# A state-space layer and a gated MLP on one core: the first layernorm's statistics on VectorE, and a seventh quad weighed in part on GpSimd

## The chip, the core and the metric

The kernel runs on one core of one Trainium2 chip. The core has five engines with queues of their own: TensorE (PE, matmuls; its weight loads are PEld), VectorE (DVE), ScalarE (ACT), GpSimd (POOL) and SyncE (SP, which issues the large DMAs here). They meet at semaphores only. The metric is the device time of one execution in microseconds (us), the median of several runs.

## The reference

For 8 sequences of 512 rows and 128 columns, in float32:

```python
h = x * rsqrt(mean(x * x) + 1e-5) * norm_w
xs, res = split(h @ in_proj_w.T)                    # 256 channels each
u = silu(causal_conv_4_taps(xs) + conv_b)
delta, Bm, Cm = split(u @ x_proj_w.T)               # 64, 16, 16
delta = softplus(delta @ dt_proj_w.T + dt_proj_b)
state = exp(delta * A) * state + (delta * u) * Bm   # a scan over the 512 rows; 256 channels x 16 states
y = sum_n(state * Cm) + u * D
x1 = layernorm(x + (y * silu(res)) @ out_proj_w.T + x)
out = layernorm(x1 + (silu(x1 @ wg.T) * (x1 @ wu.T)) @ wd.T)
```

The layernorms have no weights. The three MLP weights are integers times 1/127.

## The kernel before

One batch is one sequence. Its 256 x 16 = 4096 scans over 512 rows lie on 128 partitions as 32 blocks of 128 x 512, numbered 0 to 31. Four blocks are a **quad**, so a batch has eight quads. For each block ScalarE writes the decay exp(delta * A) into one of three PSUM banks (`exp_decay`, line 817), GpSimd multiplies du and B for a whole quad at once (`multiply`, 1216), and VectorE runs the scan (`scan`, 1442), which reads the decay from PSUM and the product from SBUF.

A finished quad is weighed by C: TensorE spreads C over the partitions (`spread_c`, 473), and VectorE multiplies the states by it (`weigh`, 1452). For the quads in the list `SHARED` (line 272) VectorE does blocks 1 to 3 only, and GpSimd does block 0 (`weigh_first`, 1247). GpSimd's weighing reads C from SBUF, where ScalarE copies it (`hold_c`, 872), and VectorE's `weigh` of such a quad waits for that copy too. Then TensorE sums the states of a quad (`sum_states`, 487 and 489), and VectorE multiplies four summed quads by the silu of res (`combine`, 1460).

While batch k is scanned, two other batches are worked on. Of batch k+1 the inputs are made: x scaled (839), turned (`h`, 509), the convolution as four matmuls per half (`xs0`, `xs1`, 516), `res0`, `res1` (518), their silus (846), `xd` (523), `z0`, `z1` (527), softplus in several steps, `d0`, `d1` and `b0` to `b3` (531 to 541). Of batch k-1 the end is made: `proj` (545, 549) adds 2x and the output product; ScalarE copies it to r1 (896) and makes sums, means and squares (901, 902, 907); GpSimd makes the reciprocal root (1252 to 1256); ScalarE normalises (823); then `gate` and `up` (571), `gate_up` on VectorE (1506), `down` (574, 578), `take_down` (935), and the second layernorm's squares (941).

No scheduler sets the order: each engine's program is written out by hand in `first_batch` (batch 0), `steady_batch` (batches 1 to 6, called middle batches here) and `last_batch` (batch 7). A tail makes the rest of batch 7. The TensorE jobs that are named above share three PSUM banks (`BANK`, line 266); a job waits until the earlier job of its bank has been taken.

SP issues the copies of du and delta over the partitions (`replicate`, 379), 256 KB each, 16 per batch: delta's block 0 of half 0, du's half 0, the rest of delta's half 0, then, after the last decay of the batch, delta's half 1 and du's half 1.

## Time and profile before

| what | us |
|---|---|
| median of 3 runs (519.75 to 520.17) | 519.96 |
| the profiled execution | 520.37 |
| its span, first to last instruction | 518.50 |
| of it: start to the first scan of batch 0 | 32.31 |
| batch 0, first scan to the next batch's first | 59.59 |
| one middle batch, first scan to the next batch's first | 58.37 |
| last batch, first scan to the end of the last weighing | 54.39 |
| VectorE busy in the span | 463.9 (89%) |
| TensorE, ScalarE, GpSimd busy | 441.4, 428.3, 421.4 |

The busy shares are means over stages with different limits, so each stage is read by itself. In a timeline row the columns are: start in us, duration in us, engine, line and operation, output <- input with its shape, count; rows that follow one another without a gap and are alike are merged. What stands in brackets is how long the engine was idle before the row, and what ended the wait. Starts of neighbouring rows can lie closer than a duration, since the end of one instruction overlaps the next.

### The profile page before, as it was taken

To read this page: it belongs to the slowest core of one execution; us is meant where nothing else is said; L and a number is where in the kernel's file an instruction comes from. 1 tells how busy PE (TensorE), PEld (TensorE's weight loads), DVE (VectorE), ACT (ScalarE), POOL (GpSimd) and SP (SyncE) were. 2 spreads that over 40 slices of the span, in tenths; PEclk is the share of its full clock that TensorE was granted. 3 is DMA by queue.
4 is the path that set the end of the run, shared out by engine and by line. 5 is a ranking of instruction groups with operands and counts; after the bars stand their busy time and mean duration, and the time that the engine had idled before them with its cause. 6 is when DMAs were issued, how large, how long until landed. Compare 5 with 4: busy or idle time off the path is not lost.

```text
span 518.5 us, 5660 instructions
## 1 busy us (share of the span) xinstructions
PE 441.4 (85%) x1728; PEld 193.9 (37%) x1728; DVE 463.9 (89%) x426; ACT 428.3 (83%) x819; POOL 421.4 (81%) x201
## 2 busy tenths in 40 slices
PE   7978878979999699978999699978999699658785
PEld 6433222422363135422363135422363135312563
DVE  6789699989998999989998999989898999999953
ACT  3589896799979997999979997999979996797532
POOL 8679899889888887889888897889888887998500
PEclk9999797997999799997999799998999899877998
DMA  8061608300660027500660026500670026400000
GB/s 241 11 121 43 162 8 221 96 1 1 162 160 24 1 48 172 126 0 1 161 166 21 1 48 166 131 0 1 163 162 22 0 47 166 113 14 6 1 21 21
DMA packets 27390, 39.29 MB, mean 76 GB/s; under 512 B 3832, under 2 KB 10072, under 8 KB 27360
## 3 DMA queue, kind: packets, MB, share of 16 engines
q1 hardware_dynamic: 25168, 38.38, 30.5%
q10 hardware_dynamic: 2192, 0.55, 0.5%
q8 instruction: 14, 0.23, 0.2%
q14 instruction: 16, 0.13, 0.1%
HBM read 3.27 MB, written 2.10 MB: 10 GB/s over the span
## 4 chain that ended last, share of the span: by engine, by line
ACT 31%; DVE 28%; PE 24%; issue 13%; DMA 2%; SPq 1%; POOL 1%; POOLq 0%; DVEq 0%; ACTq 0%
DVE state L1442 17%; ACT decay_ps L817 11%; DVE state L1452 6%; PE dense_ps L571 4%; PE dense_ps L578 3%; PE y_ps L489 2%; ACT L817 2%; PE dense_ps L518 2%; ACT squares L907 2%; DVE g L1460 2%; ACT L846 1%; ACT z_abs L854 1%; ACT x L823 1%; PE dense_ps L516 1%; PE y_ps L487 1%
## 5 line engine op out<-in xcount | busy, mean ns | idle before, releaser
L1442 DVE TENSOR_TENSOR_SCAN state<-decay_ps,prod 128x512 f32<-128x512 f32 x256 | 297.3, 1207 | 26.8 <-ACT decay_ps L817 19.9
L1216 POOL TENSOR_TENSOR prod<-du_rep,b_rep 128x2048 f32<-128x2048 f32 x62 | 281.5, 4542 | 17.8 <-DVE state L1442 16.6
L817 ACT ACTIVATE decay_ps<-delta_rep,a_neg 128x512 f32<-128x512 f32 x252 | 165.5, 687 | 18.6 <-DVE state L1442 16.9
L1452 DVE TENSOR_TENSOR state<-state,c_ps 128x1536 f32<-128x1536 f32 (+1 forms) x63 | 117.8, 1869 | 1.7 <-PE c_ps L473 0.4
L489 PE MATMUL y_ps<-state,gather 128*32 128x512 f32 x504 | 78.8, 701 | 8.5 <-POOL state L1247 6.6
L1247 POOL TENSOR_TENSOR state<-state,c_rep 128x512 f32<-128x512 f32 x48 | 61.3, 1277 | 0.5
L516 PE MATMUL dense_ps<-h_t,tap_t 128*128 128x512 f32 x128 | 58.4, 598 | 1.1 <-ACT h_t L891 1.1
L473 PE MATMUL c_ps<-bc,pick 64*128 64x512 f32 x64 | 33.4, 522 | 29.8 <-DVE state L1452 29.8
L473 PEld LDWEIGHTS c_ps<-bc,pick 64*128 64x128 f32 x64 | 12.5, 196 | 71.2 <-DVE state L1452 48.9
L516 PEld LDWEIGHTS dense_ps<-h_t,tap_t 128*128 128x128 f32 x128 | 23.2, 189 | 30.1 <-issue 30.1
L817 ACT ACT_TABLE_LOAD x24 | 30.8, 1283 | 0.4
L1242 POOL TENSOR_TENSOR z_wm<-z_ln,u 128x512 f32<-128x512 f32 x15 | 19.1, 1275 | 13.4 <-ACT z_ln L867 13.4
L571 PE MATMUL dense_ps<-x_t,gate_t 128*128 128x512 f32 x42 | 24.4, 663 | 5.4 <-ACT x_t L926 5.4
L489 PEld LDWEIGHTS y_ps<-state,gather 128*32 128x32 f32 x504 | 11.0, 116 | 42.2 <-issue 33.5
L571 PE MATMUL dense_ps<-x_t,up_t 128*128 128x512 f32 x42 | 22.8, 649 | 0.8 <-DVE g_act L1506 0.6
L876 ACT ACTIVATE b_rep<-dense_ps 128x512 f32<-128x512 f32 x31 | 17.8, 595 | 4.2 <-PE dense_ps L531 4.2
L578 PE MATMUL dense_ps<-down_t,g_act 128*128 128x128 f32 x168 | 19.9, 275 | 0.0
L518 PE MATMUL dense_ps<-h_t,res_t 128*128 128x512 f32 x32 | 18.7, 666 | 0.9 <-ACT u L846 0.9
L578 PEld LDWEIGHTS dense_ps<-down_t,g_act 128*128 128x128 f32 x168 | 19.3, 192 | 0.0
L487 PE MATMUL y_ps<-u,skip_t 128*128 128x512 f32 x32 | 18.2, 652 | 1.2 <-DVE g L1460 1.2
L1329 POOL TENSOR_TENSOR rs<-ve,powm 128x4 f32<-128x4 f32 x2 | 2.0, 1006 | 20.5 <-DVE ve L1482 20.5
L527 PE MATMUL dense_ps<-xd,dt_t 64*128 64x512 f32 x32 | 15.6, 608 | 3.2 <-ACT xd L861 3.1
(212 smaller groups left out, 691.7 us busy)
## 6 DMA issues: line engine op xcount, KB each, us to landing
du_rep<-z_wm SPq DMA_DIRECT2D x64, 256.0 KB, 4.5
delta_rep<-z_ln SPq DMA_DIRECT2D x64, 256.0 KB, 4.6
out_dram<-y_out SPq DMA_DIRECT2D x7, 256.0 KB, 2.2
state<-L_attn_in_proj_w_in ACTq DMA_DIRECT2D x1, 256.0 KB, 3.3
x_all<-L_attn_x_in SPq DMA_DIRECT2D x1, 256.0 KB, 3.8
state<-L_ffn_w_gate_in SPq DMA_DIRECT2D x1, 192.0 KB, 9.3
state<-L_ffn_w_up_in SPq DMA_DIRECT2D x1, 192.0 KB, 3.5
state<-L_ffn_w_down_in SPq DMA_DIRECT2D x1, 192.0 KB, 4.5
```

What stands on the lines that cost most here:

```text
L473: mm(c_ps[:, :], pick[R:, CHUNKS + quad % CHUNKS, :], bc[it.now][R:, :], start=True, stop=True).then_inc(c_ready, 1)
L487: mm(y_ps[:, :], skip_t[:, h, :], u[side][:, h, :], start=True, stop=False)
L489: last = mm(y_ps[DB * c:DB * c + DB, :], gather[:, :], state[quad % 2][:, c, :], start=False, stop=(q == CHUNKS - 1), tile_position=(0, DB ...
L516: last = mm(ps[:, :], tap_t[:, n, j, :], h_t[:, j:j + T], start=(j == 0), stop=(j == TAPS - 1))
L518: last = mm(ps[:, :], res_t[:, n, :], h_t[:, TAPS - 1:], start=True, stop=True)
L571: last = mm(ps[:, :], (gate_t if kind == "gate" else up_t)[:, n, :], x1_t[:, :], start=True, stop=True)
L578: last = mm(ps[:, i * P:(i + 1) * P], g_act[:, b, i * P:(i + 1) * P], down_t[:, b, :], start=False, stop=(b == HID - 1 and i == TILES - 1))
L817: A(decay_ps[n % DECAYS][:, :], decay_ps[n % DECAYS][:, :] if spread_first else delta_rep[:, h, c, :], ACT.Exp, scale=a_neg[:, col:col + 1 ...
L1216: TT(prod[quad % 2][:, :, :], du_rep[:, h, :, :], b, ALU.mult).then_inc(prod_ready, 1)
L1247: TT(state[quad % 2][:, 0, :], state[quad % 2][:, 0, :], c_rep[:, quad % CHUNKS, :], ALU.mult).then_inc(share_ready, 1)
L1442: dve.tensor_tensor_scan(state[n // BLOCKS % 2][:, n % BLOCKS, :], decay_ps[n % DECAYS][:, :], prod[n // BLOCKS % 2][:, n % BLOCKS, :], 0. ...
L1452: TT(state[quad % 2][:, mine, :], state[quad % 2][:, mine, :], c_ps[:, :].unsqueeze(1).broadcast_to([P, BLOCKS - mine.start, T]), ALU.mult ...
```

## The change

The statistics of the first layernorm move. ScalarE copied r1 in four pieces with sums, made two scaled means, and squared the four pieces with sums. Now it copies r1 in one piece, and VectorE makes mean and variance with four `bn_stats` and four `bn_aggr`. GpSimd takes the variance from there, and negates the mean with one more small product. The second layernorm's squares stay on ScalarE.

`SHARED` gains quad 3. VectorE weighs three blocks of it in place of four, GpSimd weighs the first, and ScalarE copies C for it, so that a batch has four such copies.

The hand-written order is another one on each engine, and some jobs have other banks (`up2` bank 1 in place of 0, `proj` 2 in place of 0, `xs1` 0 in place of 2).

```diff
-        SHARED = [0, 1, 2, 4, 5, 6]
+        SHARED = [0, 1, 2, 3, 4, 5, 6]
...
             def take_proj(it):
                 it.wait_full(act, "proj")
-                for i in range(TILES):
-                    last = A(r1[:, i, :], it.ps("proj")[:, i * M:(i + 1) * M], ACT.Copy, accum_out=sum1[:, i:i + 1])
-                it.take(last, "proj")
-
-            def means(it):
-                it.wait_taken(act, "proj")
-                A(nm1[:, :], sum1[:, :], ACT.Copy, scale=-1.0 / M)
-                A(nmq1[:, :], sum1[:, :], ACT.Copy, scale=-ROOT / M).then_inc(mean1_ready, 1)
-
-            def squares1(it):
-                it.wait(act, mean1_ready, 1, -1, 1)
-                for i in range(TILES):
-                    last = A(squares[:, i, :], r1[:, i, :], ACT.Square, scale=ROOT, bias=nmq1[:, i:i + 1],
-                             accum_out=sq1[:, i:i + 1])
-                last.then_inc(sq1_ready, 1)
+                it.take(A(r1[:, :, :], it.ps("proj")[:, :].rearrange("p (i m) -> p i m", m=M), ACT.Copy), "proj")
...
             def norm1(it):
-                it.wait(pool, sq1_ready, 1, -1, 1)
-                TT(ve1[:, :], sq1[:, :], epsm[:, :], ALU.add).then_inc(ve1_ready, 1)
+                it.wait(pool, mv1_ready, 1, -1, 1)
+                TT(ve1[:, :], mv1[:, :, 1], epsm[:, :], ALU.add)
+                TT(nm1[:, :], mv1[:, :, 0], minus[:, :], ALU.mult).then_inc(ve1_ready, 1)
...
+            def stats1(it):
+                it.wait_taken(dve, "proj")
+                for i in range(TILES):
+                    last = dve.bn_stats(st1[:, i, :], r1[:, i, :])
+                last.then_inc(ln1_step, 1)
+
+            def moments1(it):
+                it.wait(dve, ln1_step, 1, -1, 1)
+                for i in range(TILES):
+                    last = dve.bn_aggr(mv1[:, i, :], st1[:, i, :])
+                last.then_inc(mv1_ready, 1)
```

The order of a middle batch changes on each engine; the places that the prediction speaks of follow. The lines of the changed kernel have numbers of their own (the scan is 1443 there, the weighing 1453).

On VectorE, the first two quads of a middle batch: the rows with `decay_ps` are scans, those with `c_ps` weighings, the one with `sres` is combine 1. Before:

```order
L1442 SCALAR_TENSOR_TENSOR state<-decay_ps,prod 128x512
L1460 TENSOR_TENSOR g<-y_ps,sres 128x512
L1442 SCALAR_TENSOR_TENSOR state<-decay_ps,prod 128x512 x3
L1452 TENSOR_TENSOR state<-state,c_ps 128x1536
L1442 SCALAR_TENSOR_TENSOR state<-decay_ps,prod 128x512 x5
L1452 TENSOR_TENSOR state<-state,c_ps 128x1536
L1442 SCALAR_TENSOR_TENSOR state<-decay_ps,prod 128x512 x6
```

After:

```order
L1443 SCALAR_TENSOR_TENSOR state<-decay_ps,prod 128x512 x4
L1461 TENSOR_TENSOR g<-y_ps,sres 128x512
L1453 TENSOR_TENSOR state<-state,c_ps 128x1536
L1443 SCALAR_TENSOR_TENSOR state<-decay_ps,prod 128x512 x4
L1466 BN_STATS st<-r 128x6 x4
L1472 BN_AGGR mv<-st 128x2 x4
L1443 SCALAR_TENSOR_TENSOR state<-decay_ps,prod 128x512
L1453 TENSOR_TENSOR state<-state,c_ps 128x1536
L1443 SCALAR_TENSOR_TENSOR state<-decay_ps,prod 128x512 x5
```

Combine 1 moves from behind scan 0 to behind scan 3, the statistics stand between scans 7 and 8, and weigh 2 comes one scan earlier.

On ScalarE, the middle of the same batch, from the third C copy on (`c_rep` is a C copy, `z_abs` and `z_pos` belong to softplus, `x1` is the normalised row block, `z_e` the exponential of softplus). Before:

```order
L872 ACTIVATE c_rep<-c_ps 128x512
L854 ACTIVATE z_abs<-dense_ps0,dtb 128x512
L855 ACTIVATE z_pos<-dense_ps0,dtb 128x512
L854 ACTIVATE z_abs<-dense_ps2,dtb 128x512
L855 ACTIVATE z_pos<-dense_ps2,dtb 128x512
L823 ACTIVATE x1<-r1,nmr1,rs1 128x128 x4
L817 ACTIVATE decay_ps1<-delta_rep,a_neg 128x512
L913 ACTIVATE z_e<-z_abs 128x1024
L817 ACTIVATE decay_ps2<-delta_rep,a_neg 128x512
```

After:

```order
L864 ACTIVATE z_pos<-dense_ps0,dtb 128x512
L826 ACTIVATE decay_ps0<-delta_rep,a_neg 128x512
L863 ACTIVATE z_abs<-dense_ps2,dtb 128x512
L864 ACTIVATE z_pos<-dense_ps2,dtb 128x512
L881 ACTIVATE c_rep<-c_ps 128x512
L908 ACTIVATE z_e<-z_abs 128x1024
L832 ACTIVATE x1<-r1,nmr1,rs1 128x128 x4
L826 ACTIVATE decay_ps1<-delta_rep,a_neg 128x512
L826 ACTIVATE decay_ps2<-delta_rep,a_neg 128x512
```

Ahead of decay 16 (here into `decay_ps1`) there now stand the fourth C copy and the exponential as well; decays 14 and 15 have moved in between the softplus steps.

On VectorE, the end of a middle batch, from scan 24 on (the row with `g_act` is gate-times-up 2). Before:

```order
L1442 SCALAR_TENSOR_TENSOR state<-decay_ps,prod 128x512 x5
L1506 TENSOR_TENSOR g_act<-g_act,dense_ps 128x512
L1442 SCALAR_TENSOR_TENSOR state<-decay_ps,prod 128x512
L1452 TENSOR_TENSOR state<-state,c_ps 128x1536
L1442 SCALAR_TENSOR_TENSOR state<-decay_ps,prod 128x512 x2
L1452 TENSOR_TENSOR state<-state,c_ps 128x2048
```

After:

```order
L1443 SCALAR_TENSOR_TENSOR state<-decay_ps,prod 128x512 x5
L1453 TENSOR_TENSOR state<-state,c_ps 128x1536
L1443 SCALAR_TENSOR_TENSOR state<-decay_ps,prod 128x512
L1519 TENSOR_TENSOR g_act<-g_act,dense_ps 128x512
L1443 SCALAR_TENSOR_TENSOR state<-decay_ps,prod 128x512 x2
L1453 TENSOR_TENSOR state<-state,c_ps 128x2048
```

Weigh 6 and scan 29 come ahead of gate-times-up 2.

On GpSimd a middle batch now has the weighing of quad q's first block behind the product of quad q+1 or q+2 throughout, the first layernorm's small steps behind the product of quad 3, and the update of du's second half behind the next batch's first product. On TensorE `proj` stands behind `xs0`, the sum of quad 0 ahead of `res0`, and C for quad 6 ahead of `b0`. In the first batch on VectorE weigh 2 stands ahead of scan 12 in place of behind it.

## Rows read from the trace of the kernel before

**Rows 1.** Windows: busy us (instructions) of PE, PEld, DVE, ACT, POOL; clock; DMA.

```profile
208.73:267.10 58.37, 52.20 (x206) 22.00 (x204) 54.40 (x45) 53.20 (x105) 49.93 (x23) 0.94 0.33 79
441.76:496.15 54.39, 40.11 (x185) 18.86 (x186) 53.96 (x47) 41.54 (x85) 41.87 (x19) 0.84 0.12 33
32.31:91.90 59.59, 47.08 (x147) 17.48 (x145) 53.34 (x43) 48.50 (x76) 56.16 (x25) 0.89 0.50 119
```

**Rows 2.** Timeline of VectorE in one middle batch.

```profile
227.50 4.66 DVE L1442 TENSOR_TENSOR_SCAN state<-decay_ps,prod 128x512 f32<-128x512 f32 x4 [1.87 <-ACT decay_ps L817]
...
252.89 5.90 DVE L1442 TENSOR_TENSOR_SCAN state<-decay_ps,prod 128x512 f32<-128x512 f32 x5 [0.31 <-ACT decay_ps L817]
258.71 0.66 DVE L1506 TENSOR_TENSOR g_act<-g_act,dense_ps 128x512 f32<-128x512 f32 x1
...
262.07 2.33 DVE L1442 TENSOR_TENSOR_SCAN state<-decay_ps,prod 128x512 f32<-128x512 f32 x2
```

**Rows 3.** Timeline of TensorE in the same batch.

```profile
212.97 3.60 PE L516 MATMUL dense_ps<-h_t,tap_t 128*128 128x512 f32 x8
216.50 0.49 PE L473 MATMUL c_ps<-bc,pick 64*128 64x512 f32 x1
...
219.83 3.70 PE L516 MATMUL dense_ps<-h_t,tap_t 128*128 128x512 f32 x8
223.70 1.13 PE L518 MATMUL dense_ps<-h_t,res_t 128*128 128x512 f32 x2 [0.16 <-ACT u L846]
...
260.42 2.84 PE L578 MATMUL dense_ps<-down_t,g_act 128*128 128x128 f32 x24
```

**Rows 4.** Timeline of ScalarE in the same batch.

```profile
213.17 0.28 ACT L896 ACTIVATE r<-dense_ps 128x128 f32<-128x128 f32 x1
...
214.19 1.93 ACT L817 ACTIVATE decay_ps<-delta_rep,a_neg 128x512 f32<-128x512 f32 x3
...
217.54 0.19 ACT L901 ACTIVATE nm<-sum 128x4 f32<-128x4 f32 x1
...
217.73 0.57 ACT L872 ACTIVATE c_rep<-c_ps 128x512 f32<-128x512 f32 x1
218.20 0.39 ACT L907 ACTIVATE squares<-r,nmq 128x128 f32<-128x128 f32 x1
...
219.74 1.90 ACT L817 ACTIVATE decay_ps<-delta_rep,a_neg 128x512 f32<-128x512 f32 x3
...
224.86 0.60 ACT L846 ACTIVATE sres<-dense_ps 128x512 f32<-128x512 f32 x1 [0.15 <-PE dense_ps L518]
...
252.11 2.73 ACT L817 ACTIVATE decay_ps<-delta_rep,a_neg 128x512 f32<-128x512 f32 x4
...
263.36 0.60 ACT L935 ACTIVATE y_out<-dense_ps 128x512 f32<-128x512 f32 x1 [2.54 <-PE dense_ps L578]
```

**Rows 5.** Groups by line and shape, whole span: busy us, mean ns, idle before.

```profile
L1216 POOL TENSOR_TENSOR prod<-du_rep,b_rep 128x2048 f32<-128x2048 f32 x62 | 281.5, 4542 | 17.8 <-DVE state L1442 16.6 <-DMA du_rep<-z_wm 1.1
...
L1452 DVE TENSOR_TENSOR state<-state,c_ps 128x1536 f32<-128x1536 f32 x48 | 83.4, 1738 | 0.8 <-ACT c_rep L872 0.3
L1247 POOL TENSOR_TENSOR state<-state,c_rep 128x512 f32<-128x512 f32 x48 | 61.3, 1277 | 0.5
...
L1452 DVE TENSOR_TENSOR state<-state,c_ps 128x2048 f32<-128x2048 f32 x15 | 34.3, 2287 | 0.9 <-PE c_ps L473 0.4
```

**Rows 6.** Timeline of VectorE in the tail: statistics, moments (left out), next step.

```profile
512.42 0.89 DVE L1475 BATCH_NORM_STATS2 st<-dense_ps 128x6 f32<-128x128 f32 x4 [0.87 <-PE dense_ps L628]
...
513.76 0.17 DVE L1482 TENSOR_SCALAR ve<-mv 128x4 f32<-128x4 f32 x1
```

**Rows 7.** Timeline of VectorE in the first batch: scan 12.

```profile
57.16 1.22 DVE L1442 TENSOR_TENSOR_SCAN state<-decay_ps,prod 128x512 f32<-128x512 f32 x1 [4.33 <-POOL prod L1216]
```

**Rows 8.** Timeline of VectorE in the head: one step at two times.

```profile
25.52 0.42 DVE L1401 TENSOR_SCALAR z_wm<-z_e 128x512 f32<-128x512 f32 x1
...
36.94 1.23 DVE L1426 TENSOR_SCALAR z_wm<-z_e 128x512 f32<-128x512 f32 x1
```

More of the change, by code:

```diff
@@ L1555, in steady_batch @@
                 scans(it, 24, 29)
+                weigh(it, 6)
+                scans(it, 29, 30)
                 gate_up(it, 2)
-                scans(it, 29, 30)
-                weigh(it, 6)
                 scans(it, 30, 32)
@@ L1562, in last_batch @@
             def last_batch(it):
[L1563 removed]
+                scans(it, 0, 2)
                 combine(it, 1, -1)
[L1565 removed]
+                scans(it, 2, 5)
                 weigh(it, 0)
[L1567 removed]
+                stats1(it)
+                scans(it, 5, 7)
+                moments1(it)
+                scans(it, 7, 8)
                 weigh(it, 1)
[L1569 removed]
+                scans(it, 8, 14)
                 weigh(it, 2)
[L1571 removed]
+                scans(it, 14, 16)
                 weigh(it, 3)
```

332 lines of the change are left out of this document (171 added, 161 removed).

## The prediction

> **What bounds the kernel now.** I read the windows first, one per stage [rows 1]. A middle batch (there are six, all alike) takes 58.37 us, and VectorE is busy for 54.40 of them; ScalarE comes to 53.20, TensorE to 52.20, GpSimd to 49.93. No engine is full, so the limit is a ring of waits. The last batch is different: VectorE is busy for 53.96 of 54.39 us and is simply the bound. In the first batch GpSimd is busy for 56.16 of 59.59 us and VectorE waits for it once for 4.33 us, until 57.16, for the product of quad 3 [rows 7].
>
> The ring of a middle batch is read from the timelines of VectorE, TensorE and ScalarE side by side [rows 2 to 4], by what stands in brackets. VectorE loses 1.87 us ahead of scan 11, for ScalarE's decay. ScalarE makes that decay only behind the silus, and the last silu starts at 224.86, held for 0.15 us by TensorE: TensorE works without a gap from the first convolution (212.97) through the second (219.83) to the second gate product `res1` (223.70, held 0.16 us by a silu). From 224.86 on ScalarE has no bracket up to the decay of scan 24 at 252.11; that scan starts at 252.89, 0.31 us late for it. Five scans later comes the last gate-times-up product, then TensorE's down projection, and ScalarE waits 2.54 us for it until 263.36. Squares, the scaled x of the next batch and the next decay follow, and the next batch's scan 0 starts, again behind ScalarE, when the 58.37 us are over. So the period runs TensorE (h to res1), ScalarE (silu to decay 24), VectorE (scans 24 on), TensorE (down), ScalarE. Only what shortens a piece of it counts.
>
> **The change, part by part.**
>
> *ScalarE, ahead of the silus.* The four copies with sums take from 213.17 to 214.19, 1.02 us. One copy of the same 512 columns takes 0.60 (the row at 263.36). From 217.54 to 219.74 stand the two small scalings, a C copy (217.73 to 218.20, 0.47) and the squares, so 2.20 - 0.47 = 1.73 us go. ScalarE saves 0.42 + 1.73 = 2.15 us per batch here. But the silus wait for TensorE, which gets no less work: the convolution and the projection change places, their sum stays. The eight matmuls of a convolution take 216.50 - 212.97 = 3.53 us, so without the 0.16 us wait `res1` can start at 219.83 + 3.53 = 223.36 in place of 223.70. Of the 2.15 us, **0.34** reach the ring; the rest becomes a wait of ScalarE for TensorE.
>
> *ScalarE, behind the silus.* Quad 3 is now shared, so its C must be copied for GpSimd: one more C copy, 0.47 us, between the last silu and decay 24, where ScalarE has no free time: **+0.47**. The exponential that moves ahead of decay 16 stays within the same stretch and costs nothing at its end. Nor do the other moves between 224.86 and 252.11: the same steps in another order.
>
> *VectorE.* Four statistics and four moments are added. The tail has the same eight instructions: 512.42 to 513.76, 1.34 us [rows 6]; there they read PSUM, here SBUF, so I keep 1.0 to 1.6. Weighing three blocks of quad 3 in place of four saves 2.287 - 1.738 = 0.55 us [rows 5]. Net +0.8. In a middle batch the cover is the wait ahead of scan 11: 1.87 - 0.34 leaves 1.5 us, and 1.34 fit with 0.2 to spare; the 0.55 comes later, where decay 16 is what scan 16 waits for. So **0** in the middle; without the cover it would be 0.8. In the last batch nothing covers it.
>
> The Trainium skill's page "VectorE: DVE Perf Modes", section "The TRN2 errata — SBUF-src ops pay a fixed extra latency per instruction", lists a smaller fixed cost for SBUF sources than for PSUM sources (58 against 120 cycles); four statistics would by that page be an estimated 0.26 us cheaper than the tail's, and the sum 0.3 us smaller. No run here shows it.
>
> *VectorE, the end of the ring.* Before, gate-times-up 2 follows scan 28 and the whole down projection waits for it, as its bank is that of up 2. Now weigh 6 and scan 29 come first; but up 2 has a bank of its own, so the projection's first two thirds run ahead and only a third is left: 2.84 / 3 = 0.95 us of its 24 matmuls [rows 3]. From scan 24 to ScalarE's copy it was 263.36 - 252.89 = 10.47. Now: five scans, 258.71 - 252.89 = 5.82; the product, the scan and the weighing, which only change places, 262.07 - 258.71 = 3.36 [rows 2]; a third of the matmuls, 0.95; ends and signals, about 0.25: 10.38, **-0.1**. What hides the first two thirds is slack of TensorE, which I find to be about nothing; its loss would cost up to 0.3.
>
> *The two combines.* Combine 1 moves behind scan 3, three scans later; the projection, which waits for it, now stands behind the first convolution, 3.53 us later, so nothing is held. Combine 0 moves behind scan 21. Weigh 4, its sum and the gate and up products on TensorE then end some 0.5 us later. The second gate-times-up product ends about when decay 24 does, so I add **+0.05**.
>
> *GpSimd.* One more weighing, 1.277 us [rows 5], and a small product of about 0.2. In the middle batches it has 58.37 - 49.93 = 8.4 us free. The weighing of quad 2 now stands ahead of the product of quad 4 and waits for ScalarE's third C copy; the product is still 1.4 us early for scan 16. So 0. The update of du's second half slips behind the next batch's first product; its transfer is queued on SP behind four delta transfers that wait for the last decay, so that costs 0 too, and several us if it were needed sooner. The first layernorm's steps now follow the product of quad 3 and find the moments ready.
>
> *First batch.* The same GpSimd work stands ahead of the product of quad 3, so scan 12 stays at 57.16. Weigh 2 now fits into the 4.33 us wait (-1.65); then weigh 3 waits for its new C copy, and the added 1.28 us stands ahead of the product of quad 5. Decay 4 ahead of h's copy may wait a us for its transfer; the wait for the product covers that. I find +0.2 at the end, between -1.3 (all of weigh 2 and nothing given back) and +1.3 (the whole weighing).
>
> *Last batch.* +1.34 - 0.55 for VectorE, +0.4 as weigh 3 waits for the new copy behind the scaled y on ScalarE, +0.1 for the product of quad 3 behind a later layernorm on GpSimd: **+1.3**, with 0.7 to 1.8 as ends. The tail starts from there and moves along.
>
> *Sum.* A middle batch: -0.34 + 0.47 - 0.10 + 0.05 = about +0.1 us, times 6 = +0.6; first +0.2; last +1.3: **+2.1 us**. The profiled execution took 520.37 us (span 518.50), 0.41 more than the median 519.96; on it the sum gives 522.5, on the median **522.1**.
>
> **The rivals.** A measurement of this kernel tells about 0.2%, 1.04 us, from no change. With 1.5 us from the first and last batch, the middle batch decides: x per batch gives 519.96 + 1.5 + 6x.
>
> 1. *The relief reaches the ring* (not slower). If the C copy falls into a wait of ScalarE, or TensorE's run to `res1` ends sooner, x is -0.4 and the time 519.1, no change; below x = -0.42 it is faster. If the whole stretch to decay 24 follows ScalarE, whose tenth decay may not come before scan 7, x is about -0.7 and the time 517.3. For it speak 2.15 us of saved work and the 1.87 us wait that it ends; against it TensorE's unbroken run and the 0.15 us bracket at 224.86.
> 2. *The later products bind.* If combine 0's delay and the thin slack of the projection both show, x is +0.5 and the time 524.5. It decides once the second gate-times-up product ends after decay 24.
> 3. *Statistics held up beside GpSimd.* The same VectorE step, `z_wm<-z_e` over 512 columns, took 0.42 us once and 1.23 us beside a GpSimd product [rows 8]. If one of the eight new instructions waits like that for a whole product (4.542 us [rows 5], less 0.2 of cover), 4.3 x 6 + 4.5 = 30 us are added: 552. Against it: scans and weighings take the same time beside GpSimd throughout, and statistics may need no second path to memory. The Trainium skill states such a rule on "SBUF — State Buffer", section "Who interferes with whom": VectorE and GpSimd share a port pair under an exclusive lock. By that rule the trace's 1.23 us agrees; whether it holds for these instructions no run here shows.
>
> That the change doesn't do what it says I exclude: the order shows the statistics on VectorE and the seventh weighing.
>
> **How the numbers follow.** The forecast (+0.1 a batch, 522.1) 0.45; rival 1 without a measurable change 0.24, as faster 0.18; rival 2 0.08; rival 3 0.05. Slower is 0.45 + 0.08 + 0.05 = 0.58, same 0.24, faster 0.18. The range: 0.35 either way per middle batch (2.1 us) with the first and last batches' ends reaches from 518.4 to 524.7; outside lie rival 3 and the far halves of rivals 1 and 2, about 0.17. The likeliest case's own range is 521.0 to 523.7.
>
> **What would show it.** Right: middle batches of 58.3 to 58.6 us; VectorE busy about 55.2 in them; the wait ahead of scan 11 down to about 0.5 us and a new one of about 0.9 ahead of scan 16; ScalarE waiting for TensorE ahead of the last two silus; the last batch about 55.7 us. Wrong: a period under 58.0 (rival 1), a bracket of TensorE ahead of gate-times-up 1 with scan 24 late (rival 2), statistics of over 1 us each (rival 3), or a first batch off by more than 1.3 us.

## The result, and the profile after

The changed kernel takes 525.47 us (median, 525.30 to 526.72); the kernel before, on the same chip, 519.94. The ratio is 1.011 (95% interval 1.009 to 1.013): slower by about 5.5 us, where +2.1 was forecast. Single runs of one kernel differ here by up to 7 us (519.18 to 526.46 in e13_last_before), so below batches of profiled runs are compared, and medians with their intervals; in the traces TensorE's granted clock falls to its half in other stretches, but that this makes all of the spread is not shown. In the profiled runs the span grows from 518.50 to 523.7 us. Cut at the first scan of each batch, the 5.2 us lie here (the rest of the tail only moves along; the last weighing before is taken to its end at 496.23, not 496.15 as in [rows 1]):

| stage | before | after | difference | forecast |
|---|---|---|---|---|
| first batch | 59.59 | 64.22 | +4.63 | +0.2 |
| six middle batches | 349.86 | 348.26 | -1.60 | +0.6 |
| last batch, to the last weighing | 54.46 | 56.35 | +1.89 | +1.3 |
| wait for TensorE's last sum | 1.90 | 2.19 | +0.29 | 0 |

The windows of the changed kernel, for the first, a middle and the last batch, in the columns of [rows 1]:

```profile
32.37:96.59 64.22, 48.75 (x153) 17.81 (x155) 57.03 (x44) 49.22 (x76) 56.30 (x26) 0.87 0.45 105
212.73:270.91 58.18, 52.58 (x205) 22.48 (x204) 54.83 (x54) 51.64 (x89) 51.23 (x25) 0.91 0.33 78
444.85:501.20 56.35, 45.12 (x208) 25.65 (x209) 54.43 (x55) 39.86 (x68) 43.14 (x21) 0.85 0.12 33
```

In the first batch VectorE's busy time rises by 3.7 us, from 53.34 in [rows 1]. Of its work only `z_pos<-dense_ps` (0.73 us), which stood ahead of scan 0, came into the batch, and one weighing got 0.55 us shorter. VectorE's timeline shows where the rest lies, and the wait that stands in the place of [rows 7]:

```profile
41.75 4.53 DVE L1427 TENSOR_SCALAR z_wm<-z_e 128x512 f32<-128x512 f32 x1
...
51.78 1.73 DVE L1453 TENSOR_TENSOR state<-state,c_ps 128x1536 f32<-128x1536 f32 x1
...
58.84 1.75 DVE L1453 TENSOR_TENSOR state<-state,c_ps 128x1536 f32<-128x1536 f32 x1 [1.97 <-ACT c_rep L881]
61.61 4.57 DVE L1443 TENSOR_TENSOR_SCAN state<-decay_ps,prod 128x512 f32<-128x512 f32 x4 [1.01 <-PE y_ps L487]
```

The step of [rows 8], L1426 before and L1427 now, which the change moved behind the weighing of quad 0, takes 4.53 us in place of 1.23. GpSimd's timeline beside it, with the product of quad 2:

```profile
41.45 4.54 POOL L1213 TENSOR_TENSOR prod<-du_rep,b_rep 128x2048 f32<-128x2048 f32 x1
```

The product ends at 45.99, the step at 46.28. What stood behind it follows on TensorE: the third C broadcast (53.56) waits for weighing 1, the residual products for the broadcast, the products `xd` (58.66) for the silus, and the sum of quad 1 (60.48) stands behind these. Scan 12 waits for this sum. Besides, the first convolution now waits 2.58 us for h, whose copy on ScalarE stands behind decay 4 and that decay's transfer; it takes 5.37 us in place of 3.67, as the granted clock falls to 0.50 (1.2 GHz) behind its start (1.00 up to 39.60, 0.61 as a mean from there to 41.00, 0.50 to 42.00). That is not on this chain, as TensorE still waits 2.49 us for weighing 1 behind it. TensorE's timeline:

```profile
39.60 5.37 PE L514 MATMUL dense_ps<-h_t,tap_t 128*128 128x512 f32 x8 [2.58 <-ACT h_t L900]
...
53.56 0.79 PE L471 MATMUL c_ps<-bc,pick 64*128 64x512 f32 x1 [2.49 <-DVE state L1453]
54.28 3.31 PE L516 MATMUL dense_ps<-h_t,res_t 128*128 128x512 f32 x4
...
58.66 1.88 PE L521 MATMUL dense_ps<-u,xb_t 128*128 128x512 f32 x4
60.48 1.07 PE L487 MATMUL y_ps<-state,gather 128*32 128x512 f32 x8
```

ScalarE's timeline shows the third C copy, for which weighing 2 waits, behind the silu of those products:

```profile
56.40 0.60 ACT L855 ACTIVATE sres<-dense_ps 128x512 f32<-128x512 f32 x1 [1.81 <-PE dense_ps L516]
...
58.12 0.59 ACT L881 ACTIVATE c_rep<-c_ps 128x512 f32<-128x512 f32 x1
```

GpSimd's timeline has the product of quad 3, for which scan 12 waited before:

```profile
52.91 4.52 POOL L1213 TENSOR_TENSOR prod<-du_rep,b_rep 128x2048 f32<-128x2048 f32 x1
```

This product ends at 57.43. Before, scan 12 started 0.13 us behind its end (57.03), so the product alone would let it start at about 57.6. The sum of quad 1 ends at 61.55, weighing 2 at 60.59, and scan 12 starts at 61.61.

A middle batch on VectorE, which answers to [rows 2]:

```profile
224.27 0.84 DVE L1466 BATCH_NORM_STATS2 st<-r 128x6 f32<-128x128 f32 x4
225.15 0.38 DVE L1472 BATCH_NORM_AGGREGATE mv<-st 128x2 f32<-128x6 f32 x4
...
230.93 3.45 DVE L1443 TENSOR_TENSOR_SCAN state<-decay_ps,prod 128x512 f32<-128x512 f32 x3 [0.40 <-ACT decay_ps L826]
...
241.03 2.34 DVE L1443 TENSOR_TENSOR_SCAN state<-decay_ps,prod 128x512 f32<-128x512 f32 x2 [0.96 <-ACT decay_ps L826]
...
256.81 5.68 DVE L1443 TENSOR_TENSOR_SCAN state<-decay_ps,prod 128x512 f32<-128x512 f32 x5 [0.29 <-ACT decay_ps L826]
```

On TensorE, which answers to [rows 3]:

```profile
223.74 3.60 PE L514 MATMUL dense_ps<-h_t,tap_t 128*128 128x512 f32 x8
227.18 1.08 PE L516 MATMUL dense_ps<-h_t,res_t 128*128 128x512 f32 x2
```

On ScalarE, which answers to [rows 4]:

```profile
228.30 0.60 ACT L855 ACTIVATE sres<-dense_ps 128x512 f32<-128x512 f32 x1 [0.15 <-PE dense_ps L516]
...
256.04 2.73 ACT L826 ACTIVATE decay_ps<-delta_rep,a_neg 128x512 f32<-128x512 f32 x4
...
267.17 0.60 ACT L930 ACTIVATE y_out<-dense_ps 128x512 f32<-128x512 f32 x1 [2.22 <-PE dense_ps L576]
```

Measured from scan 0 of the batch (208.73 before, 212.73 after), the ring's pieces are:

| piece | before | after | difference | forecast |
|---|---|---|---|---|
| scan 0 to the last silu | 16.13 | 15.57 | -0.56 | -0.34 |
| last silu to decay 24 | 27.25 | 27.74 | +0.49 | +0.47 |
| scan 24 to ScalarE's copy of the down projection | 10.47 | 10.36 | -0.11 | -0.10 |
| the combine moved behind scan 21 | | | 0 | +0.05 |

The statistics take 1.2 us, the wait ahead of scan 11 has shrunk from 1.87 to 0.40 us, scan 16 waits 0.96. In the last batch VectorE, full before, has four new waits (one of 0.27 us, ahead of scan 12, is not shown), and the tail's first product waits 2.19 us in place of 1.90. TensorE also got more filler matmuls there, 14 in place of 4, whose results nothing reads; no run moves these alone. VectorE's timeline:

```profile
470.56 1.75 DVE L1453 TENSOR_TENSOR state<-state,c_ps 128x1536 f32<-128x1536 f32 x1 [0.63 <-ACT c_rep L881]
...
478.83 1.22 DVE L1443 TENSOR_TENSOR_SCAN state<-decay_ps,prod 128x512 f32<-128x512 f32 x1 [0.25 <-PE y_ps L487]
480.72 0.69 DVE L1519 TENSOR_TENSOR g_act<-g_act,dense_ps 128x512 f32<-128x512 f32 x1 [0.67 <-PE dense_ps L569]
...
503.38 0.69 DVE L1505 TENSOR_TENSOR g<-y_ps,sres 128x512 f32<-128x512 f32 x1 [2.19 <-PE y_ps L599]
```

### The profile page after: what moved, and what is told of

Read it like the earlier page. It is cut to its first block, busy times and chain, and to the rows that moved or that the text cites. A ratio compares the mean times of both kernels' runs of the same rounds, so it can differ in the third digit from the quotient of the medians.

```text
span 523.7 us, 5696 instructions
## 1 busy us (share of the span) xinstructions
PE 445.7 (85%) x1750; PEld 202.6 (39%) x1750; DVE 469.6 (90%) x482; ACT 418.1 (80%) x708; POOL 431.8 (82%) x217
## 4 chain that ended last, share of the span: by engine, by line
ACT 32%; PE 31%; DVE 21%; issue 8%; POOL 5%; DMA 2%; SPq 1%; POOLq 0%; DVEq 0%; ACTq 0%
DVE state L1443 14%; PE dense_ps L514 9%; ACT decay_ps L826 8%; ACT L826 5%; DVE state L1453 5%; PE dense_ps L516 3%; POOL prod L1213 3%; PE y_ps L487 3%; PE dense_ps L576 3%; PE dense_ps L547 2%; ACT g_act L896 2%; ACT x L832 2%; ACT L896 2%; ACT L925 1%; PE c_ps L471 1%
## 5 line engine op out<-in xcount | busy, mean ns | idle before, releaser
L826 ACT ACTIVATE decay_ps<-delta_rep,a_neg 128x512 f32<-128x512 f32 x252 | 168.1, 687 | 37.7 <-DVE state L1443 35.2
L1453 DVE TENSOR_TENSOR state<-state,c_ps 128x1536 f32<-128x1536 f32 (+1 forms) x63 | 113.5, 1802 | 5.8 <-ACT c_rep L881 5.0
L1244 POOL TENSOR_TENSOR state<-state,c_rep 128x512 f32<-128x512 f32 x56 | 71.4, 1276 | 25.5 <-ACT c_rep L881 24.8
L514 PE MATMUL dense_ps<-h_t,tap_t 128*128 128x512 f32 x128 | 60.0, 612 | 2.6 <-ACT h_t L900 2.6
L569 PE MATMUL dense_ps<-x_t,gate_t 128*128 128x512 f32 x42 | 27.2, 733 | 0.8 <-ACT x_t L921 0.8
L569 PE MATMUL dense_ps<-x_t,up_t 128*128 128x512 f32 x42 | 21.0, 610 | 1.3 <-ACT b_rep L885 1.3
L881 ACT ACTIVATE c_rep<-c_ps 128x512 f32<-128x512 f32 x32 | 19.0, 595 | 1.4 <-PE c_ps L471 1.0
L496 PE MATMUL dense_ps<-x_all,ident 128*128 128x256 f32 x60 | 19.8, 453 | 0.0
L552 PE MATMUL dense_ps<-ident,x 128*128 128x128 f32 x28 | 7.1, 405 | 14.0 <-ACT x L832 14.0
```

Of the source, the lines that this page charges most:

```text
L496: mm(it.ps(name)[:, 0:2 * P], ident[:, :], x_all[:, 0:2, :], start=True, stop=True)
L514: last = mm(ps[:, :], tap_t[:, n, j, :], h_t[:, j:j + T], start=(j == 0), stop=(j == TAPS - 1))
L569: last = mm(ps[:, :], (gate_t if kind == "gate" else up_t)[:, n, :], x1_t[:, :], start=True, stop=True)
L826: A(decay_ps[n % DECAYS][:, :], decay_ps[n % DECAYS][:, :] if spread_first else delta_rep[:, h, c, :], ACT.Exp, scale=a_neg[:, col:col + 1 ...
L1244: TT(state[quad % 2][:, 0, :], state[quad % 2][:, 0, :], c_rep[:, quad % CHUNKS, :], ALU.mult).then_inc(share_ready, 1)
L1453: TT(state[quad % 2][:, mine, :], state[quad % 2][:, mine, :], c_ps[:, :].unsqueeze(1).broadcast_to([P, BLOCKS - mine.start, T]), ALU.mult ...
```

## The experiments

**The held-up step, undone** (e1_step_early; from the changed kernel, VectorE's first batch):

```diff
                 relu_z(Iteration(-1), 1)
+                second_half()
                 scans(it, 3, 4)
                 weigh(it, 0)
-                second_half()
```

> The changed kernel with one line moved: in the first batch VectorE's step z_wm<-z_e of 512 columns goes back ahead of scan 3, from behind the weighing of quad 0. Theory H (the step is held up): in the changed kernel it took 4.53 us (41.75 to 46.28) because a GpSimd product of 4.54 us ran beside it, and weighing 1, TensorE's third C broadcast, the residual branch, the third C copy and weighing 2 all stood behind it; beside the split product it takes 0.4 to 1.3 us, scan 12 starts at about 57.9 in place of 61.61, and the first batch takes 60.5 to 61.2 us in place of 64.22: 521.3 to 522.8 us. Rival O (the new order of the first batch does it by itself: weighing 2 now stands ahead of scan 12, the third C broadcast ahead of the residual branch): VectorE waits for GpSimd or TensorE instead, scan 12 stays after 61 us, and the time is 524.5 to 525.5 us.

Measured: 526.43 us, ratio 1.0083 (1.0053 to 1.0113). The first batch does what theory H says: the step takes 1.29 us, scan 12 starts at 57.53, and the batch takes 60.75 us, 3.5 less. The median does not follow, though three of the ten runs took 521.64 to 522.36, as H forecast. In the profiled run (526.99) the second batch takes 60.26 us in place of 57.97, the last stretch (scan 0 to the tail's first product) 61.14 in place of 58.53. The windows of the same 13 us of the second batch, in this kernel and in the changed one:

```profile
117.00:130.00 13.00, 10.98 (x28) 3.38 (x28) 11.75 (x11) 12.95 (x20) 12.84 (x6) 0.50 0.01 2
```

```profile
120.46:133.46 13.00, 11.24 (x34) 3.60 (x33) 11.75 (x11) 12.95 (x20) 12.84 (x6) 0.68 0.00 1
```

The granted clock is 0.50 (1.2 GHz) for all of it here, 0.68 as a mean there. TensorE's gate products and its sums for the next delta come later, ScalarE's copy of these stands ahead of decay 23, and scan 23 (134.29) waits 1.86 us. Rival O falls: scan 12 came at 57.53, not after 61.

**The same step alone, in the kernel before** (e2_before_step_late):

```diff
-                scans(it, 0, 3)
-                second_half()
-                scans(it, 3, 4)
+                scans(it, 0, 4)
                 weigh(it, 0)
-                scans(it, 4, 10)
+                scans(it, 4, 5)
+                second_half()
+                scans(it, 5, 10)
```

> The kernel before with one line moved: the same VectorE step goes from ahead of scan 3 to behind scan 4, where GpSimd's product of quad 2 (41.59 to 46.11 in the kernel before) runs. Theory H: the step takes 3 to 4 us and ends with that product; weighing 1 ends about 3 us later, TensorE's third C broadcast and all behind it too, and scan 12 starts at 58 to 60 us in place of 57.16 (part of the 4.33 us wait covers it): 521 to 523 us. Rival O: the step takes about 0.42 us wherever it stands and the kernel stays within 0.5 us of 520.

Measured: 523.58 us, ratio 1.0056 (1.0039 to 1.0073), a little over what H gave. The first batch takes 63.03 us (+3.44), every middle batch what it took before, within 0.02. VectorE, then GpSimd:

```profile
41.54 4.73 DVE L1426 TENSOR_SCALAR z_wm<-z_e 128x512 f32<-128x512 f32 x1
...
60.02 1.22 DVE L1442 TENSOR_TENSOR_SCAN state<-decay_ps,prod 128x512 f32<-128x512 f32 x1 [3.90 <-PE y_ps L489]
```

```profile
41.44 4.55 POOL L1216 TENSOR_TENSOR prod<-du_rep,b_rep 128x2048 f32<-128x2048 f32 x1
```

The step ends 0.28 us after the product. The 4.33 us wait of [rows 7] does not cover it: scan 12 now waits for TensorE's sum, which stands behind the C broadcast that waits for the late weighing 1.

**Weighing 2 back behind scan 12, the step left where the change has it** (e3_weigh2_late):

```diff
-                scans(it, 9, 12)
+                scans(it, 9, 13)
                 weigh(it, 2)
-                scans(it, 12, 16)
+                scans(it, 13, 16)
```

> The changed kernel with one line moved: in the first batch weighing 2 goes back behind scan 12, as in the kernel before; the held-up step stays where it is. Theory H: the step still takes 4.5 us, scan 12 still waits for the sum of quad 1 until about 61.5, and weighing 2 and what follows come later, not earlier: 525 to 527 us. Rival O (weighing 2 ahead of scan 12 is what costs): scan 12 starts at about 58 and the time falls to 522 to 523 us.

Measured: 528.44 us, ratio 1.0169 (1.0123 to 1.0215); the step takes 4.62 us, the first batch 65.58, and weighing 3 now waits 2.41 us for its C copy. Slower, as H says, and by more than it says; scan 12 starts at 59.95, between H's 61.5 and O's 58, behind the sum of quad 1. So weighing 2 ahead of scan 12 is a gain in the change, not a cost.

**What is held up, and until when.** Two kernels with probes in the middle batches of the changed one, ahead of weighing 2 (e10_probe) and ahead of weighing 3 (e12_probe_product):

```diff
+                if quad == 2 and 0 < it.k0 < B - 1:
+                    TS(probe_a[:, :], c_ps[:, :], 1.0, -1.0, ALU.add, ALU.add)
+                    TS(probe_b[:, :], c_rep[:, 2, :], 1.0, -1.0, ALU.add, ALU.add)
...
+                if quad == 3 and 0 < it.k0 < B - 1:
+                    dve.bn_stats(probe_s[:, :], c_rep[:, 3, 0:M])
+                    TS(probe_b[:, :], c_rep[:, 3, :], 1.0, -1.0, ALU.add, ALU.add)
```

> The changed kernel with two more VectorE steps ahead of weighing 2 in each middle batch, on scratch tiles: the same operation as z_wm<-z_e over 512 columns, once with its source in PSUM (c_ps) and once with source and target in SBUF (c_rep). GpSimd weighs and multiplies there (in the changed kernel 234.01 to 239.78). Theory H: the step from SBUF to SBUF is held to the end of the GpSimd instruction that runs, 1 to 5 us, the one from PSUM is not and takes 0.6 to 0.8. Rival: both take under 1 us, and what held z_wm<-z_e was something else in the first batch. The time itself says nothing here, as the probes stand in the path.

> The changed kernel with two more VectorE steps ahead of weighing 3 in each middle batch, on scratch tiles: one statistic of 128 columns, then the operation of z_wm<-z_e over 512 columns, both from SBUF to SBUF. There they fall into the middle of a GpSimd product (quad 4, 235.24 to 239.78 in the changed kernel). In e10_probe they fell on the end of a 1.27 us weighing, the step from SBUF to SBUF took 0.68 us and ended 0.27 us after the weighing, and the next product took 4.72 us in place of 4.54. Theory H: the statistic takes 0.2 to 0.35 us, beside the product as alone; the step is held until the product has ended and ends 0.25 to 0.3 us after it, whenever it began. Rival: both run at their own pace, the step in 0.4 to 0.7 us. The time itself says nothing here.

The first probe missed H's numbers and met the rival's: both steps took 0.67 to 0.69 us in all six batches, as the step from SBUF met only the end of a weighing. VectorE and GpSimd there:

```profile
236.62 0.68 DVE L1456 TENSOR_SCALAR probe_b<-c_rep 128x512 f32<-128x512 f32 x1
```

```profile
235.76 1.27 POOL L1246 TENSOR_TENSOR state<-state,c_rep 128x512 f32<-128x512 f32 x1 [2.96 <-ACT c_rep L883]
236.98 4.72 POOL L1215 TENSOR_TENSOR prod<-du_rep,b_rep 128x2048 f32<-128x2048 f32 x1
```

The weighing ends at 237.03, the step at 237.30, and the product is 0.18 us longer than the usual 4.54: now GpSimd waited. The second probe fell into the middle of a product. VectorE, GpSimd:

```profile
238.84 0.29 DVE L1455 BATCH_NORM_STATS2 probe_s<-c_rep 128x6 f32<-128x128 f32 x1
239.05 1.55 DVE L1456 TENSOR_SCALAR probe_b<-c_rep 128x512 f32<-128x512 f32 x1
```

```profile
235.78 4.54 POOL L1215 TENSOR_TENSOR prod<-du_rep,b_rep 128x2048 f32<-128x2048 f32 x1
240.27 1.47 POOL L1246 TENSOR_TENSOR state<-state,c_rep 128x512 f32<-128x512 f32 x1
```

The statistic takes 0.29 us in the middle of a product; the step is held until the product has ended (240.32), ends at 240.60, and the weighing behind is 0.20 us longer than usual. The other five batches show 1.53 to 1.55. Theory H stands; the rival falls.

Not every GpSimd instruction holds the step. The row of 0.42 us in [rows 8] (25.52 to 25.94) lies inside one too, a power over 24 columns in the head of the kernel before:

```profile
24.96 4.16 POOL L1201 TENSOR_TENSOR x_rs<-x_ms,powm 128x24 f32<-128x24 f32 x1
```

Products and weighings, of 512 columns and more, hold the step in every trace; what sets the power apart was not tested.

The Trainium skill, page "SBUF — State Buffer", section "Who interferes with whom", says that VectorE and GpSimd share a port pair, that the one that comes second is blocked for the other's whole instruction, that VectorE's `tensor_scalar` can enter the modes that need the pair, and that an instruction with at most one SBUF input outside these modes does not contend. By that rule the traces of the products and weighings agree, the 4.72 us product included; the 0.42 us step inside the power does not, and there the measurement decides.

**The whole first batch back**, on the changed kernel: order on all engines as before, quad 3 still shared (one C copy behind decay 16, one weighing behind the product of quad 4). One kernel keeps the changed kernel's banks (e4_first_before), the other takes those of the kernel before for this batch (e8_first_before_banks):

```diff
-            return (HEAD_BANK if k < 0 else BANK)[name]
+            return (HEAD_BANK if k < 0 else FIRST_BANK if k == 0 else BANK)[name]
```

> The changed kernel with the whole first batch in the order of the kernel before, on all engines; quad 3 stays shared, so there is one more C copy on ScalarE (behind decay 16) and one more weighing on GpSimd (behind the product of quad 4). Middle and last batches are those of the changed kernel. Both theories: the first batch takes 59.6 to 61 us; as six middle batches together took 348.3 us in place of 349.9 and the last batch with the tail 2.2 us more, the time is 520.5 to 522.2 us. If it stays above 524, the sharing of quad 3 is what costs in the first batch, and not the order.

> The changed kernel with the first batch of the kernel before on all engines, with that batch's own PSUM banks too (in e4_first_before one bank served two tiles in the other order, and TensorE waited 3.98 us for it); quad 3 stays shared, so one C copy and one weighing more. The first batch takes 59.6 to 60.6 us. If TensorE's clock holds in the second and the last batch as in the changed kernel, the time is 520.5 to 522 us; if it falls there as in e1_step_early, 524 to 527 us. A first batch over 62 us would mean that the sharing of quad 3, not the order, costs there.

e4_first_before gave 533.45 us, ratio 1.0243 (1.0217 to 1.0269), with a first batch of 64.17: tiles b2 and d1 shared a bank in the other order, and TensorE waited 3.98 us for b2's copy. The time is over the 524 from which the sharing of quad 3 was to be blamed, but the bank makes it so, and it tells nothing of the change. e8_first_before_banks gave 523.82 us, ratio 1.0061 (1.0037 to 1.0085); in the profiled run, the fastest of the ten (521.34), the first batch takes 59.06 us, under the forecast, and, as it starts 0.62 us later, ends at 91.99, before at 91.90; the second takes 58.22. So the seventh weighing and the fourth C copy cost nothing in the first batch; the order with its banks does, all of the 4.63 us, and what TensorE's clock did under that order is in it.

**The middle batch, part by part**, each on the kernel before. The statistics alone (one copy, no sums and squares on ScalarE), behind scan 5 (e5_stats_alone), and two scans later (e11_stats_scan7):

```diff
                 weigh(it, 0)
-                scans(it, 4, 9)
+                scans(it, 4, 6)
+                stats1(it)
+                moments1(it)
+                scans(it, 6, 9)
```

> The kernel before with the statistics of the first layernorm alone moved to VectorE: one copy on ScalarE in place of four with sums, no scalings and squares there; four statistics and four moments on VectorE behind scan 5 of a middle batch (in the last batch behind the weighing of quad 0 and scan 6). Order, banks and the six shared quads stay. By the working of the prediction, ScalarE saves about 2.15 us ahead of the silus, and only the 0.15 and 0.16 us in which it and TensorE waited for each other reach the ring: a middle batch takes 58.0 to 58.25 us in place of 58.37; VectorE's wait ahead of scan 11 falls from 1.87 to about 0.6; the last batch grows by 1.1 to 1.4 us, as nothing covers the statistics: 519.5 to 520.8 us. Rival R (the whole stretch follows ScalarE): middle batches of about 57.7 us, 517 to 518. Rival S (a statistic is held up beside GpSimd as z_wm<-z_e was): some of the eight take over 1 us each, 530 us or more.

> e5_stats_alone with the eight VectorE steps of a middle batch two scans later, behind scan 7. In e5 a middle batch took 58.84 us in place of 58.37, though VectorE's wait ahead of scan 11 was still 1.57 us. Theory P (the place decides): behind scan 5 they delay scans 6 and 7, which free the banks for ScalarE's decays 9 and 10, and the silus stand behind these; behind scan 7 nothing of ScalarE waits, and a middle batch takes 58.1 to 58.4 us: 520 to 521.5 us. Rival (VectorE's 1.2 us or GpSimd's later layernorm cost as such): 58.8 us again, 524.

Both missed. The first: 524.04 us, ratio 1.0075 (1.0060 to 1.0090), a middle batch 58.84. VectorE and ScalarE, scan 0 at 209.35:

```profile
218.52 0.85 DVE L1447 BATCH_NORM_STATS2 st<-r 128x6 f32<-128x128 f32 x4
...
228.59 4.66 DVE L1424 TENSOR_TENSOR_SCAN state<-decay_ps,prod 128x512 f32<-128x512 f32 x4 [1.57 <-ACT decay_ps L815]
```

```profile
225.95 0.60 ACT L844 ACTIVATE sres<-dense_ps 128x512 f32<-128x512 f32 x1 [0.15 <-PE dense_ps L516]
```

The last silu starts 16.60 us after scan 0 in place of 16.13, +0.47, and the batch is 0.47 longer. Rivals R and S fall; the relief is real, but scans 6 and 7 come 1.2 us later, and ScalarE's decays 9 and 10, behind which the silus stand, wait for them. The second: 529.48 us, ratio 1.0176 (1.0145 to 1.0208), a middle batch 59.6. Its last silu (227.38, scan 0 at 211.69) comes at 15.69, 0.44 earlier than before, as theory P says; but GpSimd waits for the moments ahead of the product of quad 3, weighing 1 stands behind that product, and TensorE's sum behind the weighing. GpSimd, then VectorE at scan 12:

```profile
224.42 0.20 POOL L1233 TENSOR_TENSOR ve<-mv,epsm 128x4 f32<-128x4 f32 x1 [2.88 <-DVE mv L1453]
```

```profile
233.15 3.45 DVE L1424 TENSOR_TENSOR_SCAN state<-decay_ps,prod 128x512 f32<-128x512 f32 x3 [1.91 <-PE y_ps L487]
```

Quad 3 alone added to the shared ones (e6_share_alone; GpSimd weighs it ahead of the product of quad 5):

```diff
-        SHARED = [0, 1, 2, 4, 5, 6]
+        SHARED = [0, 1, 2, 3, 4, 5, 6]
...
                 z_parts(it, 1)
+                hold_c(it, 3)
                 normalise(it)
```

> The kernel before with quad 3 alone added to the shared ones: a fourth C copy on ScalarE per batch (in a middle batch behind the last z part), a seventh weighing on GpSimd, VectorE's weighing of quad 3 over three blocks in place of four; nothing else moves. By the prediction the copy lies in ScalarE's stretch from the last silu to decay 24 that has no free time, so a middle batch takes 58.37 + 0.47 = 58.8 us; first and last batches change by 0.3 at most: 522 to 523.5 us. Rival (the copy falls into a wait, or VectorE's 0.55 us count): middle batches of 58.2 to 58.4 us, 519 to 520.3.

Missed on the high side: 533.14 us, ratio 1.0256 (1.0226 to 1.0286), a middle batch 59.75, the last stretch 57.90 in place of 56.36. ScalarE in a middle batch, VectorE in the last:

```profile
237.87 0.60 ACT L872 ACTIVATE c_rep<-c_ps 128x512 f32<-128x512 f32 x1 [0.74 <-PE c_ps L473]
```

```profile
476.50 1.75 DVE L1460 TENSOR_TENSOR state<-state,c_ps 128x1536 f32<-128x1536 f32 x1 [1.17 <-ACT c_rep L872]
```

ScalarE's stretch from the last silu to decay 24 grows from 27.25 to 28.62 us by the copy, and 0.74 of it is waiting: C is broadcast into one PSUM tile, and weighing 2, which frees it, stands behind scan 14 here. In the last batch 0.98 us of VectorE's new waiting stands ahead of scan 15, for a decay ahead of the copy: TensorE's sum of quad 1 took 1.93 us at a clock of 0.50 there, where the kernel before has 1.06 at 1.00. So the 1.54 us of this stretch are not the sharing's alone. Alone the parts cost 0.47 to 1.2 and 1.38 us a middle batch; in the changed kernel all together gain 0.2. There GpSimd's layernorm stands behind the product of quad 3, weighing 2 a scan earlier and the normalising behind the copy; that these moves make the difference fits the waits above, but none was tried singly.

**The last batch back**, on the changed kernel (order, banks, statistics on ScalarE, quad 3 whole on VectorE in this batch; e13_last_before), and then the first batch as well, so that the middle batches alone are the changed ones (e9_mid_only):

```diff
+                whole = quad not in SHARED or quad == 3 and it.k0 == B - 1
...
+                mine = slice(0 if whole else 1, BLOCKS)
```

> The changed kernel with the last batch alone put back: order and banks of the kernel before, statistics on ScalarE, quad 3 weighed whole by VectorE there. First and middle batches are those of the changed kernel, the held-up step too. If the last batch's 2.2 us belong to the change (statistics 0.8, shared quad 3 with its C copy 1.5, by e5_stats_alone and e6_share_alone), the last stretch falls from 58.53 to 56.3 to 56.6 and the time from 525.5 to 523.1 to 523.6 us. If they belong to the state that the earlier batches leave, the last stretch stays over 58 us and the time at 525 or more.

> Only the six middle batches are those of the changed kernel; first and last batch have order and banks of the kernel before on all engines, the last one also its statistics on ScalarE and quad 3 weighed whole by VectorE (in the first batch quad 3 stays shared). In e8_first_before_banks the first batch took 59.06 us and the middle ones 58.2, but the last stretch 58.65 in place of 56.36. Theory: that 2.2 us is the statistics (0.8 in e5_stats_alone) and the shared quad 3 (1.5 in e6_share_alone), so the last stretch returns to about 56.4, and the time to 518.5 to 519.5 us where TensorE's clock falls as in the profiled run of e8; runs in which it falls elsewhere are 2 to 5 us longer. Rival (the last batch is longer because of the state in which the middle batches leave it): the last stretch stays over 58 us and the time over 521.

The first: 522.55 us, ratio 1.0058 (1.0023 to 1.0093), a little under what was expected. The last stretch takes 56.25 us: the 2.2 us go with the code of the last batch. Its first batch, the same code as in the changed kernel, took 62.71 us in place of 64.22, with weighing 2 waiting 0.57 in place of 1.97 us; so up to 1.5 of the 4.63 us differ between profiled runs of one code. The traces show where: the third C broadcast starts at 53.59 here and 53.56 there, but the residual products behind it take 1.99 us at a clock of 1.00 here, and 3.31 there, at 0.70 as a mean from 52 to 56. The second: 519.48 us beside 520.33, ratio 0.9976 (0.9957 to 0.9996), a quarter of a per cent faster than the kernel before, and faster than the changed one. Its profiled run took 521.32, 1.8 above the median, with a last stretch of 58.18 us and TensorE's clock at 0.69 in the first 29 us of it; so the forecast of 56.4 there is seen in e13_last_before, not in this trace. Here the sum of quad 1 took 1.94 us at a clock of 0.50, and scan 15 waits 1.62 us for ScalarE's decay, as in e6_share_alone. With the last batch as before, the last stretch takes 56.25 to 56.36 us in three traces and 58.18 in this one; with the changed one, 58.53 to 58.84 in four and 60.88 to 61.14 in three. So about 2.2 us belong to the code, and some 2 to 2.6 us more come and go between traces with either.

**Filler for TensorE's clock**, on the kernel with the step undone (e7_early_stirred):

```diff
                 sum_states(it, 1)
+                stir(it, "z0", 2)
                 job(it, "z0")
                 job(it, "z1")
+                stir(it, "gate0", 3)
                 spread_c(it, 3)
...
                 sum_states(it, 0)
-                stir(it, "x1", 1)
+                stir(it, "x1", 5)
                 sum_states(it, 1)
```

> The changed kernel with the step z_wm<-z_e ahead of scan 3, as in e1_step_early, and with filler matmuls of 256 columns on TensorE: in a middle batch two ahead of the delta projection and three ahead of the fourth C broadcast, in the last batch five in place of one ahead of the sum of quad 1. They stand where TensorE waited 1.1 to 2.8 us. In e1_step_early the granted clock was at its half in the second batch from about 117 to 131 us (in the changed kernel 116 to 123), and in the last batch from 458 to 466, where a gate product took 2.05 us in place of 1.10; batches took 60.26 and 61.14 us in place of 57.97 and 58.53. Theory C (the half clock in these two places is what gave back the gain of the step): the second batch comes to 57.8 to 58.4 us, the last stretch to 58.5 or less, and the time to 520.5 to 522.5 us in all runs. Rival (the gain is lost for another reason): 525 to 527 us, as e1_step_early.

Measured: 524.36 us, ratio 1.0065 (1.0042 to 1.0088), outside theory C's range. Where the filler kept the clock up, the batch came out as theory C says: the second at a clock of 1.00 takes 57.85 us. But the third then takes 59.50 and the last stretch 59.97. That the half clock took the step's gain in the second batch is shown by this. For the last batch it is not: the filler did not bring it back, and why the clock falls there in one kernel and not in the other stays open.

## Why the prediction was right or wrong

Two of the ring's pieces came as forecast; the step that failed is the path of the first batch, put at +0.2 us and measured at +4.63. That the time came out slower, as forecast, was luck: without the first batch the stages add up to +0.6 us (-1.60 + 1.89 + 0.29), and the prediction itself can tell only 1.04 us from no change.

*First batch, +0.2 within 1.3: wrong, +4.63.* The step that failed is "the same GpSimd work stands ahead of the product of quad 3, so scan 12 stays at 57.16". The product did end in time, at 57.43, but scan 12 also waits for the sum of quad 1, and a chain that the prediction did not follow led to it and ended at 61.55: `z_wm<-z_e`, weighing 1, TensorE's third C broadcast, the residual products, their silus, the sum. The move of `z_wm<-z_e` was put at nothing without a reason, though its two times stood in [rows 8]: its price depends on the GpSimd instruction that runs beside it, and the new place is inside a 4.54 us product, so it took 4.53 us. The mechanism was named, as rival 3, and laid on the wrong instructions, the statistics, seven times; it struck this one, once, and moving it back takes 3.5 us off the batch (60.75), moving it late in the kernel before adds 3.44. Up to 1.5 of the 3.5 us (the batch of 62.71 in e13_last_before, with the step still held) came by the lower clock under the residual products, 3.31 us in place of 1.99. The remaining 1.2 us (60.75 against 59.59) come with the rest of the new order; how much of them is TensorE's clock was not separated. The late h, of which it says "the wait for the product covers that", was covered: in e1_step_early, with h as late, the product ends at 57.40 and scan 12 starts 0.13 us behind it.

*Middle batch, +0.1: -0.27 on average, nearer to rival 1's -0.4.* The copy behind the silus (+0.47) measured +0.49, the end of the ring (-0.10) -0.11, the combine nothing in place of 0.05. The relief ahead of the silus was under-sized, -0.34 against -0.56: the second convolution starts 0.09 us earlier in the batch, and `res1` follows after 3.44 us in place of 3.87, where 3.53 had been taken, so that it starts 0.52 us earlier. Of the waits named, scan 11's (0.5) came as 0.40 and scan 16's (0.9) as 0.96; ScalarE waits for TensorE ahead of the last silu only, and the first silu follows decay 10, which waits 0.32 us for scan 7. That is rival 1's condition, TensorE's run to `res1` ending sooner, come true in part; the period of 58.2 us lies between the forecast's 58.3 to 58.6 and rival 1's 58.0.

*Statistics, 0 in the middle: it fits, for a narrower reason than given.* Eight steps took 1.2 us against 1.34 assumed, and in the changed order, behind scan 7, no cost of theirs shows. But the cover is not the wait ahead of scan 11 as such: behind scan 5 the same steps cost 0.47 us a batch, and behind scan 7 with GpSimd's layernorm ahead of the product 1.2. On the errata cited from the Trainium skill, the groups of the changed kernel give 275 ns for a statistic from SBUF and 288 from PSUM, 0.05 us on four and not the estimated 0.26; here the measurement decides.

```profile
L1466 DVE BATCH_NORM_STATS2 st<-r 128x6 f32<-128x128 f32 x28 | 5.9, 275 | 0.0
...
L1488 DVE BATCH_NORM_STATS2 st<-dense_ps 128x6 f32<-128x128 f32 x8 | 1.8, 288 | 1.7 <-PE dense_ps L626 0.9 <-PE dense_ps L605 0.8
```

*Last batch, +1.3 within 0.7 to 1.8: too small, +1.89 and 0.29 in the sum behind it.* The terms were wrong both ways. VectorE's busy time grows by 0.40 us and not by 1.34 - 0.55 = 0.79 (54.03 before, up to 496.23, and 54.43); the statistics alone made the stretch 0.80 longer. Its waiting grows by 1.5 us (0.44 to 1.92) and not by the 0.5 booked: the wait for the new copy is 0.63 where 0.4 was taken, and the waits for a gate product (0.67), a decay (0.27) and a sum (0.25) stood in no term but for 0.1. With the statistics alone and with the shared quad alone the wait in the tail stays at 1.90, so neither makes the last 0.29; by the order it is four scans in a row ahead of the last weighing, so that TensorE's sum gets its first blocks later, which no run shows by itself.

*The range.* Its ends as named (2.1 us from the middle batches, -1.3 to +1.3 from the first, 0.7 to 1.8 from the last) add up to 517.9 to 525.8, and not to the stated 518.4 to 524.7. That 525.47 would lie in the wider one says nothing for the working, as the first batch alone is off by 4.4 us.

## What to carry to other kernels

Before a VectorE step from SBUF to SBUF (`tensor_scalar`) is moved, look what GpSimd runs at its new place: beside a product or a weighing it lasted here until that instruction had ended. A wait covers an engine's own time, but not the chain that starts from what the engine releases; follow each release to the wait you mean to hide it behind, and list every releaser of that wait, not only the one that came last so far. And an edit that costs time alone may gain with a new order, so test the order of each stage by itself: here the middle batches gained 0.3 us each and the first and last lost 6.8 together.

## What the runs showed of the hardware

A VectorE `tensor_scalar` of 512 columns from SBUF to SBUF took 4.53, 4.73 and 1.55 us beside GpSimd products, ending 0.28 to 0.29 us after each, and 0.42 us inside a GpSimd power over 24 columns that ran for 4.16; a statistic took 0.29 us beside a product. The other way round a GpSimd product took 4.72 us in place of 4.54, and a weighing 1.47 in place of 1.27, where the VectorE step came first. TensorE's clock decided more than expected: moving one VectorE step 4.6 us forward in the first batch lengthened the second by 2.3 us in the profiled run (e1_step_early), where the granted clock was 0.50 for 13 us in place of a mean of 0.68.
